# Mixture-of-experts layers of a decoder: the second tile's weights asked for behind the first rows' landing, a copy and a cast reordered, a 2 MB load moved

### What does this kernel compute?

```python
def _L0_ffn_ref(x, w_up, w_down, b_up, b_down, w_router):   # TOP_K = 2
    logits = jnp.einsum('bsd,ed->bse', x, w_router)
    top_vals, top_idx = jax.lax.top_k(logits, TOP_K)
    router_weights = jax.nn.softmax(top_vals, axis=-1)
    up = jnp.einsum('eud,bsd->bseu', w_up, x) + b_up
    h = jax.nn.gelu(up, approximate=False)
    down = jnp.einsum('edu,bseu->bsed', w_down, h) + b_down
    sel = jnp.take_along_axis(down, top_idx[..., None], axis=2)
    return jnp.einsum('bskd,bsk->bsd', sel, router_weights)

def _L1_ffn_ref(x, gate_w, gate_b, w1, b1, w2, b2):
    ...
    for i in range(n_exp):
        wi = wf[:, i:i + 1]                       # the row's score for expert i, 0 where it isn't picked
        h = jax.nn.relu(xf * wi @ w1[i] + b1[i])
        y = h @ w2[i] + b2[i]
        out = jnp.where(wi > 0, y, out)           # so the last picked expert counts
    ...
x = _layernorm(x + _L0_ffn_ref(x, ...))
...
x = _layernorm(x + _L1_ffn_ref(x, ...))
```

### What does the change do?

In both expert layers SyncE now waits for the landing of the first tile's rows, asks for the rows of the second tile, then for its up weights, then for the rows of the third tile, and only then for the second tile's down weights; all three pairs of table entries are read ahead of that. ScalarE casts the first tile's down weights before it waits for the scatter and asks for the first rows. VectorE copies the first turned rows ahead of the first remainder. TensorE runs 17 unused matmuls instead of 12 ahead of the first tile in the second layer. The two 1 MB loads into `mlpw` are issued one layer later, behind the context loads of the third layer's cross-attention.

```diff
--- before.py
+++ after.py
@@ -676,14 +676,13 @@
                 next_weights(SUBS[sub.index - 1])
                 first_context(SUBS[sub.index + 2])
                 sp.wait_ge(table_ready, n + 1)
-                registers(0)
-                registers(1)
+                for i in range(3):
+                    registers(i)
+                sp.wait_ge(xrow_in[g % 3], 16 * (g // 3 + 1))
+                rows_to(1)
                 up_weights(1)
+                rows_to(2)
                 down_weights(1)
-                registers(2)
-                sp.wait_ge(sent, 16 * B * sum(PICKS[:n + 1]))
-                rows_to(1)
-                rows_to(2)
                 up_weights(2)
                 down_weights(2)
                 for i in range(count):
@@ -769,7 +768,7 @@
                     nxt = SUBS[sub.index + 1]
                     if nxt.index in (2, 5):
                         expert_tiles(nxt)
-                    if nxt.index == 5:
+                    if nxt.index == 8:
                         for i in range(2):
                             sp.dma_start(mlpw[:, i, :], ring_dram[RING_X + i, :, :]).then_inc(mlp_in, 16)
                     if nxt.index == 11:
@@ -1940,7 +1939,7 @@
                                           [wdn_hi[:, g % 2, cols], wdn_lo[:, g % 2, cols]], start=(k == 0), stop=(k == 7))
                     mm.then_inc(edn_ready, 1)
 
-                for _ in range(12 if n else 7):
+                for _ in range(17 if n else 7):
                     warm(bank[3], 256)
                 pe.wait_ge(wt_done, n + 1)
                 turned(0)
@@ -2513,15 +2512,6 @@
 
             def experts(sub, func):
                 n = sub.index // 3
-                route_exps(n, 2)
-                act.wait_ge(wt_T, n + 1)
-                nc.scalar.copy(wtT[:, 0:HALF], bank[1][0:8, 0:HALF])
-                nc.scalar.copy(wtT[:, HALF:2 * HALF], bank[2][0:8, 0:HALF]).then_inc(wt_done, 1)
-                first = tile_of(n, 0)
-                if first >= 3:
-                    act.wait_ge(xtile_T, first - 2)
-                act.wait_ge(sent, 16 * B * sum(PICKS[:n + 1]))
-                act.dma_start(xrow[:, first % 3, :], slots[0, :, :]).then_inc(xrow_in[first % 3], 16)
 
                 def wdn_rounded(i):
                     g = tile_of(n, i)
@@ -2530,7 +2520,17 @@
                         act.wait_ge(edn_ready, g - 1)
                     nc.scalar.copy(wdn_hi[:, g % 2, :], wdn[:, g % 2, :]).then_inc(wdn_high, 1)
 
+                route_exps(n, 2)
+                act.wait_ge(wt_T, n + 1)
+                nc.scalar.copy(wtT[:, 0:HALF], bank[1][0:8, 0:HALF])
+                nc.scalar.copy(wtT[:, HALF:2 * HALF], bank[2][0:8, 0:HALF]).then_inc(wt_done, 1)
+                first = tile_of(n, 0)
                 wdn_rounded(0)
+                if first >= 3:
+                    act.wait_ge(xtile_T, first - 2)
+                act.wait_ge(sent, 16 * B * sum(PICKS[:n + 1]))
+                act.dma_start(xrow[:, first % 3, :], slots[0, :, :]).then_inc(xrow_in[first % 3], 16)
+
                 for i in range(TILES[n]):
                     g = tile_of(n, i)
                     act.wait_ge(wup_in[g % 3], 16 * (g // 3 + 1))
@@ -3449,8 +3449,8 @@
                         dve.wait_ge(stored[g % 3], 16 * (g // 3))
                     dve.tensor_copy(yrow[:, g % 3, :], bank[6 + g % 2][:, 0:DM]).then_inc(edn_done, 1)
 
+                turned_in(0)
                 wdn_rest(0)
-                turned_in(0)
                 turned_in(1)
                 for i in range(count):
                     htile_split(i, 0)
```

### What does the profiler show before the change?

One profiled execution on the slowest core, in us unless ns is written; L12 is line 12 of the kernel. 1 busy time (PEld: TensorE's weight loads), 2 busy tenths in 40 slices (PEclk: granted clock), 3 DMA queues, 4 the chain that ended last, 5 costly groups with the idle time before them and its releaser, 6 DMA issues.

```text
span 1718.4 us, 42793 instructions
## 1 busy us (share of the span) xinstructions
PE 1539.4 (90%) x15956; PEld 1293.5 (75%) x15956; DVE 1027.2 (60%) x2467; ACT 745.7 (43%) x1630; POOL 407.8 (24%) x627
## 2 busy tenths in 40 slices
PE   7998999879996889998897788996999999899998
PEld 6876777679994766766897666775876777799897
DVE  3664887657776565664576663556345555566764
ACT  3333876436653335643364315651664555211110
POOL 2223776620005431111001334432111111000101
PEclk9998999999997999988999899998999999999999
DMA  5443110079961003100895001101002000033232
GB/s 198 163 157 125 39 31 14 23 277 355 354 228 44 2 1 99 30 16 12 318 359 212 7 16 46 41 15 50 2 1 77 29 27 2 26 123 107 89 107 62
DMA packets 41988, 166.83 MB, mean 97 GB/s; under 512 B 6115, under 2 KB 16995, under 8 KB 30307
## 3 DMA queue, kind: packets, MB, share of 16 engines
q1 hardware_dynamic: 39234, 158.88, 26.1%
q0 software_dynamic: 2304, 5.51, 1.0%
q10 hardware_dynamic: 288, 0.26, 0.0%
HBM read 140.22 MB, written 24.41 MB: 96 GB/s over the span
## 4 chain that ended last, share of the span: by engine, by line
PE 73%; DVE 10%; issue 7%; ACT 4%; POOL 4%; DMA 2%; DVEq 0%; POOLq 0%; ACTq 0%; SPq 0%
PE bank L1924 8%; PE bank L1872 6%; PE bank L1874 6%; PE bank L1873 6%; PE bank L1507 4%; PE bank L825 3%; PE bank L1531 3%; PE bank L834 3%; PE bank L1543 2%; PE bank L1493 2%; PE bank L799 2%; PE bank L1335 2%; PE bank L1488 2%; PE bank L926 2%; PE bank L1323 1%
## 5 line engine op out<-in xcount | busy, mean ns | idle before, releaser
L3608 POOL TENSOR_TENSOR mv<-mv,cst 112x1 f32<-112x1 f32 x88 | 20.3, 230 | 697.3 <-DVE mv L2625 697.3
L1924 PE MATMUL bank<-xtile,wup 128*128 128x128 f32 x1120 | 136.3, 282 | 3.6 <-DVE xtile L3425 3.6
L1924 PEld LDWEIGHTS bank<-xtile,wup 128*128 128x128 f32 x1120 | 132.9, 198 | 4.7 <-DVE xtile L3425 4.7
L2585 ACT ACTIVATE tmp<-bank,ffs 128x448 f32<-128x448 f32 x48 | 30.5, 636 | 183.7 <-PE bank L1874 183.7
L3431 DVE TENSOR_TENSOR wdn_lo<-wdn,wdn_hi 128x2048 fp32r<-128x2048 f32 x35 | 80.2, 2292 | 48.7 <-ACT wdn_hi L2531 48.7
L2070 ACT COPY xT<-bank 128x224 f32<-128x224 f32 (+1 forms) x96 | 33.3, 347 | 169.5 <-PE bank L806 164.1
L3774 POOL TENSOR_SCALAR arena<-arena,c_lo 112x375 f32<-112x375 f32 x64 | 98.0, 1544 | 36.9 <-ACT c_lo L2300 36.7
L2541 ACT ACTIVATE htile<-bank,wup 128x128 f32<-128x128 f32 x280 | 79.9, 369 | 32.7 <-PE bank L1924 28.9
L2531 ACT CAST wdn_hi<-wdn 128x2048 fp32r<-128x2048 f32 x35 | 66.5, 1901 | 60.4 <-PE bank L1874 53.7
L799 PE MATMUL bank<-ffs 128*128 128x256 f32 (+1 forms) x354 | 92.4, 406 | 0.0
L3950 POOL DMA_INDIRECT ygot<-slots,arena x24 | 23.0, 957 | 274.4 <-DMA slots<-yrow 264.0
(11 more groups left out here) (392 smaller groups left out, 4228.3 us busy)
## 6 DMA issues: line engine op xcount, KB each, us to landing
wup<-in_moe_up SPq DMA_DIRECT2D x35, 1028.0 KB, 7.6
wdn<-in_moe_dn SPq DMA_DIRECT2D x35, 1024.0 KB, 6.6
vspace<-in_ring SPq DMA_DIRECT2D x40, 512.0 KB, 4.1
ctxs<-parts SPq DMA_DIRECT2D x30, 564.0 KB, 3.8
slots<-mlpw SPq DMA_DIRECT2D x11, 1024.0 KB, 6.5
parts<-ctxs SPq DMA_DIRECT2D x8, 564.0 KB, 3.1
slots<-yrow SPq DMA_DIRECT2D x35, 128.0 KB, 7.4
xrow<-slots SPq DMA_DIRECT2D x33, 128.0 KB, 5.3
```

Source lines behind the costliest of these rows:

```text
L1924: mm = pe.matmul(bank[2 + 2 * (g % 2) + m // 4][:, m % 4 * ROWS:(m % 4 + 1) * ROWS], wup[:, g % 3, k * HID + 128 * m:k * HID + 128 * m + 1 ...
```

### How long did it take before?

| what | value |
|---|---|
| time, median of 3 runs | 1721.92 us (1720.63 to 1724.26) |
| profiled execution: time, span | 1720.2 us, 1718.4 us |
| granted TensorE clock, mean of the span | 0.956 |
| TensorE busy | 1539.4 us (90%) |
| VectorE, ScalarE, GpSimd busy | 1027.2, 745.7, 407.8 us (60%, 43%, 24%) |
| chain that ended last, by engine | PE 73%, DVE 10%, issue 7%, ACT 4%, POOL 4%, DMA 2% |
| `wup` loads | 35 of 1028 KB, median 7.6 us from issue to landing |
| `wdn` loads | 35 of 1024 KB, median 6.6 us |
| DMA rate in the busiest of 40 slices | 354 to 359 GB/s |
| 32 matmuls of one tile's up product, in the steady part | 3.57 us |
| 32 matmuls of the first tile's up product, first and second layer | 6.04 and 6.79 us |

### What was predicted before the run?

Expert tiles run one after another on TensorE, so the first tile's start, the weights keeping up and what follows the last tile count. Gains of 4.2 + 2 + 2 + 3.5 = 11.7, taken as 11, gave 1711 us (1706.5 to 1717).

### Faster or slower?

The edit hardly moved the run time (-0.46%).

| | before | changed |
|---|---|---|
| time, median | 1720.63 us (1717.77 to 1724.26, 11 runs) | 1712.93 us (1709.06 to 1717.21, 11 runs) |
| ratio, 95% interval | | 0.9954 [0.9943, 0.9965] |
| profiled execution: time, span | 1720.2, 1718.4 us | 1709.06, 1707.3 us |
| granted TensorE clock, mean | 0.956 | 0.961 |

The kernel is 0.46% faster, 7.9 us by the ratio (6.0 to 9.8). The profiled execution of the changed kernel is its fastest run, so the two spans differ by more, 11.1 us.

A forecast was written before the change was run, and what follows sets the result against it.

The forecast's parts named there:

- First layer, the first rows land 4.2 us sooner: First expert layer: first rows, asked for ahead of the second tile's weights, land near 363.5; 4.2 us gained.
- Second layer, 2 us by copying the first rows ahead of the remainder and 2 more by a warm clock: Second expert layer: first matmuls start near 833 instead of 834.99, 2 us; five more warm matmuls shorten them, 2 us.
- I count 2 of the 2.9 us: Second layer's warm-clock term: first 32 matmuls nearer 3.57 than 6.79 us, second tile's up weights just in time; 2 us.
- a weight stream that starts later as the way to a slower kernel: Both expert layers: stream 1.7 to 5 us later, 35 tiles each wait 0.5 us, 17.5 in all; 1728; slower 0.04.
- 0.7 us off its sum for stalls and cooler clocks: Whole kernel: the sum of 11.7 us taken as 11 for what stalls and cooler clocks give back.
- The gather behind the second layer, 3.5 us: Behind the second expert layer's last tile: gather takes 6.26 us beside a 2 MB load; moving the load gains 3.5 us.
- the sum of 11.7 us: Both expert layers and the gather behind the second: 4.2 + 2 + 2 + 3.5 us gained.

### Why was the prediction right, and where a step of it missed?

Predicted were 1711 us (1706.5 to 1717) and an improvement by 11 us; measured were 1712.93 and 7.9 us. The forecast started from 1721.92 us, and the kernel before measured 1720.63 beside the changed one, so the time came nearer than the gain, by luck. Moments below are counted from the start of a layer's last scatter of rows, so that two kernels can be compared. The fifth tile's up product is the landmark at which the start-up is over: from there on the tiles follow each other every 6.67 us.

The main cause of the outcome is the order in which the loads are asked for ahead of the first expert layer's first tile. Before, 2 MB of the second tile's weights were asked for just ahead of the first 128 KB of rows, which then took 6.87 us to land; with the change these weights are asked for behind the landing of the rows, which then take 2.18 us. With the new order of SyncE alone in the kernel before, the time fell by 0.27% (interval 0.09% to 0.46%), 4.7 us, and the fifth tile started 4.15 us sooner in the first layer and 1.39 in the second; with everything of the change but this order, the kernel took 0.9991 of the time before. The Trainium skill, "DMA: Bandwidth & Descriptors", section "Queues, rings and completion order", says that each DMA engine takes what one queue holds in the order of the ring. By that rule a small load behind large ones waits until the engines have got through them, and the trace agrees: in the changed kernel the fourth tile's 128 KB, asked for at 366.13 us behind what was left of the second and third tiles' weights, landed 10.05 us later. The first tile's rows stand on another queue than the weights (ScalarE's, not SyncE's), so their 6.87 us are no case of that rule. They are what the trace shows, as are 6.86 and 6.21 us in the two other kernels that keep the old order.

**First layer, the first rows land 4.2 us sooner:** right in kind, somewhat too small in size. The prediction had the request wait for the end of ScalarE's cast; in the trace the cast runs from 357.91 to 359.80 us and the request goes out at 358.92, during it. So the rows landed 5.88 us behind the last scatter instead of 11.06, 5.2 us sooner. The first up product started 5.4 us sooner. TensorE had idled 1.18 us ahead of it instead of 6.36, and it took 3.84 us at a granted clock of 1.00 instead of 6.04 at 0.50 for the most part. That put the second tile 7.0 us ahead. At the fifth tile 4.63 us were left.

**Second layer, 2 us by copying the first rows ahead of the remainder and 2 more by a warm clock:** the step that failed is that these 4 us would last, and in it "I count 2 of the 2.9 us", as if the weights kept up. The copy did come 2.0 us sooner, and the first product did take 3.84 us instead of 6.79, but at the fifth tile 0.88 us was left of the 4. The prediction had the second tile's up weights land just as they were wanted, 3 us from request, or 3 us later if the down weights shared the engines. They took 6.2 us and came some 2 us too late; the third tile's rows behind them ended a wait of 2.83 us, and TensorE's clock fell for the next product, 5.37 us. This is the windows view of the changed kernel there (columns: stretch, length, busy PE, PEld, DVE, ACT, POOL, clock, DMA share, GB/s):

```profile
829.00:831.00 2.00, 0.00 (x0) 0.00 (x0) 1.91 (x4) 0.42 (x2) 0.00 (x0) 1.00 1.07 441
831.00:833.00 2.00, 1.78 (x14) 1.78 (x15) 0.42 (x1) 0.00 (x0) 0.00 (x0) 0.86 1.00 423
833.00:835.00 2.00, 2.00 (x11) 2.00 (x11) 0.00 (x0) 1.31 (x1) 0.00 (x0) 0.50 1.03 427
```

TensorE's column is empty in the first line and the DMA engines are full in all three. With five warm matmuls fewer the fifth tile of this layer stayed where it was in the trace (34.13 us behind the last scatter against 34.51), so there the warm clock was paid for and not used; the time of that kernel, 0.9973 of before against 0.9954, doesn't settle it. SyncE's new order is not what took the 4 us away. With its old order put back and the rest of the change left in, TensorE waited 2.77 us at the same place and the fifth tile started at 34.95 us, though the DMA engines had moved 4.1 MB in the first 14 us instead of 3.3. Of the parts, SyncE's order alone brought the fifth tile forward by 1.39 us, all the rest alone by 0.44 and both together by 0.88.

**What the new order costs:** the prediction named a weight stream that starts later as the way to a slower kernel, and took 0.7 us off its sum for stalls and cooler clocks. In the first layer it shows: 7.0 us of lead at the second tile were 4.63 at the fifth. While the first rows are on their way the DMA engines are nearly idle. The windows view of the kernel before at the start of the first layer:

```profile
358.00:360.00 2.00, 2.00 (x13) 1.78 (x12) 0.00 (x0) 0.94 (x2) 0.00 (x0) 1.00 0.81 307
360.00:362.00 2.00, 1.40 (x7) 0.90 (x5) 0.00 (x0) 0.81 (x1) 0.00 (x0) 1.00 0.99 258
362.00:364.00 2.00, 0.00 (x0) 0.00 (x0) 0.88 (x1) 1.08 (x1) 0.00 (x0) 1.00 1.03 415
```

and of the changed one:

```profile
358.00:360.00 2.00, 2.00 (x10) 1.47 (x8) 0.00 (x0) 1.80 (x2) 0.00 (x0) 1.00 0.12 38
360.00:362.00 2.00, 0.47 (x3) 0.20 (x2) 0.32 (x1) 0.00 (x0) 0.00 (x0) 1.00 0.23 64
362.00:364.00 2.00, 1.84 (x16) 1.84 (x17) 2.00 (x2) 0.00 (x0) 0.00 (x0) 1.00 0.79 222
```

Over these 6 us the first kernel moves 2 x (307 + 258 + 415) = 1960 KB and the second 648 KB. That is 1.3 MB, some 3 us at the 400 GB/s and more that both reach when full. There is little slack to win it back in. Each tile asks for 2.3 MB, rows and store with it, in a pitch of 6.67 us; the DMA view of the kernel before over its steady part, 382 to 502 us, shows the engines at 90% or more in nearly every one of 40 slices (the line of tenths) at a mean of 345 GB/s:

```profile
DMA  9999999999999999998999999999999999999972
GB/s 348 345 352 345 342 320 400 375 323 345 348 371 335 413 342 360 346 363 304 365 415 367 312 323 388 369 367 354 334 352 362 373 346 345 283 410 398 310 278 91
DMA packets 10083, 41.45 MB, mean 345 GB/s; under 512 B 1120, under 2 KB 5600, under 8 KB 5600
```

So TensorE waits in the first three or four tiles. Two runs point to the rate of the loads rather than the place of the small ones: with the third and fourth tiles' rows asked for ahead of the weights the waits came back one or two tiles later and the time stayed (0.9960 against 0.9954), though the down weights were then asked for 2 us later as well; and with 1 MB less to load at the start of each layer the fifth tiles started 3.0 and 2.8 us sooner.

**The gather behind the second layer, 3.5 us:** right, 6.26 us to 2.73. With the 2 MB load moved alone the stretch lost 3.51 us in the trace and the next layer's opening started 3.3 us sooner; the time of that kernel, 0.9990 [0.9972, 1.0008], doesn't settle it by itself.

So the sum of 11.7 us stands against 8.96 in the three stretches that the change touches: 4.63 for 4.2, 0.88 for 4, 3.45 for 3.5. The copy, the cast and the warm matmuls have next to no part in it: SyncE's order alone reaches the fifth tiles at 35.09 and 34.00 us against 34.61 and 34.51 with all of them. The copy order and the cast were not tried by themselves.

What stays open is why stretches in which the edits have next to no part differ between profiles by 2 to 5 us. What can be read is the clock. Between the two expert layers one stretch of self-attention took 23.85 us at a mean granted clock of 0.79 in the kernel before and 21.02 at 1.00 in the changed one. Behind the second layer, after the same idle time of 3.10 us, 16 projections took 2.04 us in the kernel before (granted clock 1.00 from 961 to 965 us) and 3.76 in the changed one (0.50 from 949 to 955 us). In the first of these places the changed kernel and three variants of it that keep the late loads of the second tile's weights and the moved 2 MB load are all faster than the four kernels that lack one of the two. Whether the change brings that about or chance does can't be told from one profile each.

### What carries over to other kernels?

A small load that everything waits for must not stand behind megabytes of loads that nobody needs yet: holding back 2 MB for one latency was worth 4 to 5 us here. But ask what the stream of loads behind allows: where it keeps the engines over 90% busy, a lead of the first tile comes back in part as waits in the next ones (7.0 us became 4.63), and one that doesn't move the loads comes back nearly whole (of 2 us, with a first product 3 us shorter, 0.44 were left). And look at what is asked for just behind the last tile: a load with no deadline near it belongs in a stretch whose DMA row reads 0.

### What did the runs show of the hardware?

The rows of the first tile and the weights ahead of them were asked for on different queues (ScalarE's and SyncE's), and the 128 KB still took 6.87 us to land (6.86 and 6.21 in the two other kernels with this order) against 1.9 to 2.3 on nearly idle engines: a queue of its own did not get it past 2 MB that had been asked for 1.2 and 1.8 us before.

An idle TensorE of nearly the same length was followed by either clock: ahead of the third tile of the first expert layer 2.28 us was followed by 1.00 in the changed kernel and 2.49 us by 0.50 in the one that differs from it in a later layer only. There the two waits before it were longer as well (1.87 and 1.60 us against 1.18 and 0.84), so it may not be chance. In a later projection 3.10 us was followed by 1.00 in the kernel before and by 0.50 in the changed one. A term of 1.5 to 3 us for the clock (3.84 us for an up product against 5.37, 6.04 and 6.79) is thus one that a prediction can only give with a chance.

With every engine full the windows show 386 to 441 GB/s over 2 us, and 420 GB/s over the 10 us from 366 us of the changed kernel. The Trainium skill, "DMA: Bandwidth & Descriptors", section "Specifications", gives 435 GB/s as the ceiling of the fabric and some 358 as the share of one core in its memory; here, with one core at work, the trace comes up to the first (441 in its fullest window, whose share of 1.07 shows that a single window is good to several per cent only) and passes the second.
